# Another order of the steps in the first attention block and its tail, in a kernel of two attention and mixture-of-experts blocks

**Trace summary.** One profiled execution on the slowest core, in us unless ns is written; L12 is line 12 of the kernel. 1 busy time (PEld: TensorE's weight loads), 2 busy tenths in 40 slices (PEclk: granted clock), 3 DMA queues, 4 the chain that ended last, 5 costly groups with the idle time before them and its releaser, 6 DMA issues.

```text
span 305.3 us, 5311 instructions
## 1 busy us (share of the span) xinstructions
PE 233.5 (76%) x1952; PEld 189.1 (62%) x1952; DVE 157.4 (52%) x503; ACT 115.9 (38%) x202; POOL 142.6 (47%) x203
## 2 busy tenths in 40 slices
PE   2867799998934489999944888899987169999900
PEld 1746666666623368999943665565555159999900
DVE  3987446476575454434114864468885122343206
ACT  4033646865402025343400177976612004424200
POOL 6734800971543721656571300880667611655640
PEclk9999999999975559999995899999998758999965
DMA  7999980200100144100015910200001161001115
GB/s 235 303 238 389 241 186 2 70 3 0 37 17 18 45 116 117 32 20 25 24 46 171 369 83 2 69 2 2 26 28 36 35 177 42 27 28 34 31 46 173
DMA packets 26962, 27.07 MB, mean 89 GB/s; under 512 B 3208, under 2 KB 23987, under 8 KB 26677
## 3 DMA queue, kind: packets, MB, share of 16 engines
q1 hardware_dynamic: 23941, 21.64, 25.4%
q0 software_dynamic: 2560, 4.08, 4.1%
q10 hardware_dynamic: 432, 0.98, 0.9%
HBM read 16.82 MB, written 10.79 MB: 90 GB/s over the span
## 4 chain that ended last, share of the span: by engine, by line
PE 53%; DVE 18%; issue 7%; DMA 7%; ACT 6%; POOL 6%; POOLq 1%; SPq 0%; DVEq 0%; ACTq 0%
PE ps L1442 14%; PE ps L1431 11%; PE ps L1224 6%; PE ps L1201 5%; PE ps L1156 3%; DVE stats L793 2%; PE ps L1207 2%; POOL sent L527 2%; DMA xres<-x 2%; DMA xe<-back 2%; PE ps L1176 2%; ACT probT L669 2%; PE ps L1418 2%; DMA sent<-hidk,slotu 2%; DVE norm L1030 1%
## 5 line engine op out<-in xcount | busy, mean ns | idle before, releaser
L573 POOL DMA_INDIRECT back<-probT,pairu x48 | 46.4, 968 | 35.2 <-DVE probT L1001 15.3
L1442 PE MATMUL ps<-w,hT 128*128 128x128 f32 (+1 forms) x384 | 45.0, 274 | 0.0
L1442 PEld LDWEIGHTS ps<-w,hT 128*128 128x128 f32 (+1 forms) x384 | 44.2, 183 | 0.0
L1156 PE MATMUL ps<-blank,identr 128*128 128x256 f32 x90 | 29.6, 492 | 17.8 <-DMA sent<-hidk,slotu 9.1
L669 ACT ACTIVATE probT<-ps 77x1024 f32<-77x1024 f32 x32 | 32.6, 1020 | 24.7 <-PE ps L1207 16.8
L527 POOL DMA_INDIRECT sent<-hidk,slotu x32 | 31.9, 998 | 18.4 <-issue 9.2
L542 POOL TENSOR_TENSOR w1lo<-hT,w1hi 128x256 fp32r<-128x256 f32 x32 | 23.7, 746 | 34.8 <-ACT w1hi L642 32.7
L814 DVE TENSOR_REDUCE peak<-ps 128x8 fp32r<-128x616 f32 x32 | 25.4, 794 | 23.1 <-PE ps L1176 22.9
L1156 PEld LDWEIGHTS ps<-blank,identr 128*128 128x128 f32 x90 | 21.6, 250 | 22.8 <-issue 10.1
L1201 PE MATMUL ps<-qst,kst 100*78 100x256 f32 x128 | 29.2, 300 | 4.1 <-ACT qst L652 3.4
L706 ACT ACTIVATE hT<-ps 128x321 f32<-128x321 f32 x32 | 14.1, 441 | 34.5 <-PE ps L1431 34.3
(11 more groups left out here) (166 smaller groups left out, 450.7 us busy)
## 6 DMA issues: line engine op xcount, KB each, us to landing
sent<-blank SPq DMA_DIRECT2D x16, 193.5 KB, 8.2
xe<-sent SPq DMA_DIRECT2D x16, 193.5 KB, 4.0
back<-blank SPq DMA_DIRECT2D x16, 128.0 KB, 5.0
hT<-w1b SPq DMA_DIRECT2D x4, 512.0 KB, 6.8
w<-w2b SPq DMA_DIRECT2D x1, 2048.0 KB, 13.5
xe<-back SPq DMA_DIRECT2D x8, 256.0 KB, 3.7
hT<-w1d SPq DMA_DIRECT2D x4, 512.0 KB, 5.8
w<-w2d SPq DMA_DIRECT2D x1, 2048.0 KB, 11.8
```

Of the source, the lines that this page charges most:

```text
L573: pool.indirect_dma_start(back[m], bass.IndirectOffsetOnAxis(ap=pairu[0:n, e, c:c + 1], axis=0), ye[0:n, e, c, :], None, bounds_check=NPAI ...
L1156: pe.matmul(ps[:, bank, 0:GQ], ident, blank[:, 0:2, 0:D], start=True, stop=True)
L1442: last = pe.matmul(ps[0:n, 6 + k % 2, c * P:(c + 1) * P], hT[:, e % 2, f, c * P:c * P + n], w2[:, e, f, :], start=(f == 0), stop=(f == FC ...
```

**Timings so far.**

| what | value |
|---|---|
| time, median of 3 runs | 307.46 us (307.01 to 312.3) |
| the profiled execution: its time, its span | 307.01 us, 305.3 us |
| TensorE busy | 233.5 us (76%) |
| VectorE busy | 157.4 us (52%) |
| GpSimd busy | 142.6 us (47%) |
| ScalarE busy | 115.9 us (38%) |
| 60 to 80 us (attention loop): TensorE busy, granted clock | 17.93 us, 1.00 |
| 80 to 100 us (tail): TensorE busy, granted clock | 11.17 us, 0.69 |
| 100 to 110 us (tail): TensorE busy, granted clock | 4.87 us, 0.50 |

**Task.**

```python
x = x + xattn0(layernorm(x), ctx)      # rope, bias by distance, softmax, out, gate:
#   gate = sigmoid(att @ Wgate.T + b);  gate * att + (1 - gate) * residual
x = x + ffn0(layernorm(x))             # top 2 of 8 by logits, softmax of the two,
#   sum of w_k * (silu(h @ W1[e] + b1) @ W2[e] + b2)
x = x + xattn1(layernorm(x), ctx)
x = x + ffn1(layernorm(x))             # as above without biases, capacity 321, plus a residual
```

**Patch.** Delays are now given for each group. In the first block the early groups' steps come one to two units sooner (on TensorE, `project` of groups 0 to 2 and the first groups' `logits` stand ahead of the maxima in a unit), the loop ends with the last unit of attention, and what remains goes by one list, TAIL, that every engine follows for its own steps. In that list group 3's division (`attended`) no longer stands behind group 1's slots, and group 2's `choose` stands between that division and group 3's gated output. GpSimd sends group 0 in the loop and groups 1, 2, 3 after it. The low parts of the first experts' weights are made at turns 4, 5, 6, 9 in place of 6, 7, 8, 9. Group 3's router results go to another PSUM bank (BS + 1 in place of BR), so that its turn waits for the end of the maxima and not for group 2's slots. In the second block, GpSimd's last addition (`residual` of group 3) comes after the last send.

```diff
-PE_STEPS = [dict(project=4, turn=8, logits=9, ranks=10, next_context=8, next_parts=10, next_keys=11,
-                 turn3=6, logits3=8, ranks3=9),
+PE_STEPS = [dict(project=(3.5, 3.5, 3.5, 0), turn=(6, 6, 0, 0), logits=(6.5, 6.5, 0, 0), ranks=(9, 8, 0, 0)),
...
-DVE_STEPS = [dict(attended=5, projected3=6, residual3=6, hidden3=8, projected=7, residual=7, hidden=9,
-                  choose=11, slots=12, next_context=12, next_parts=13, next_keys=14, choose3=10, slots3=11),
+DVE_STEPS = [dict(attended=(4, 4, 4, 0), projected=(6, 6, 6, 0), residual=(6, 6, 6, 0), hidden=(7, 7, 0, 0),
+                  choose=(9, 8, 0, 0), slots=(11, 10, 0, 0)),
...
-ACT_STEPS = [dict(tanh3=4, tanh=5, copies=8, turned=8),
+ACT_STEPS = [dict(tanh=(4, 4, 4, 0), copies=(8, 8, 0, 0), turned=(6, 6, 0, 0)),
...
-POOL_STEPS = [dict(deviation=9, residual=12, send=14),
-              dict(deviation=5, residual=7, send=10)]
+POOL_STEPS = [dict(deviation=(6, 6, 0, 0), send=(11, 0, 0, 0)),
+              dict(deviation=(5, 5, 5, 5), residual=(7, 7, 7, 0), send=(10, 10, 10, 10))]
+TAIL = [("hidden", 2), ("numden", 3), ("turn", 2), ("attended", 3), ("turned", 2), ("logits", 2), ("copies", 2), ("project", 3),
+        ("choose", 2), ("tanh", 3), ("ranks", 2), ("projected", 3), ("residual", 3), ("slots", 2), ("hidden", 3),
+        ("turn", 3), ("turned", 3), ("logits", 3), ("copies", 3), ("choose", 3), ("next_context", 3), ("ranks", 3),
+        ("slots", 3), ("next_parts", 3), ("next_keys", 3)]
...
-WEIGHT_TURNS = [[6, 7, 8, 9], [3, 4, 5, 6]]
+WEIGHT_TURNS = [[4, 5, 6, 9], [3, 4, 5, 6]]
...
+        def routing_bank(m, g):
+            return BS + 1 if m == 0 and g == GROUPS - 1 else BR
...
             route(0)
+            deviations(of_group(2))
+            send(0, 1)
+            deviations(of_group(3))
+            send(0, 2)
+            send(0, 3)
             give_back(0)
...
             route(1)
+            residual(GROUPS - 1)
             give_back(1)
...
             def turn(m, g):
                 pe.wait_ge(s_hid[m], g + 1)
-                if g >= 1:
+                if routing_bank(m, g) != BR:
+                    pe.wait_ge(s_peak[m], UNITS)
+                elif g >= 1:
                     pe.wait_ge(s_slot[m], g)
...
+                    for name, g in due(PE_STEPS[a], u - 0.5):
+                        steps[name](a, g)
                     if u + 1 < UNITS:
                         maxima(a, u + 1)
...
+                for name, g in TAIL if a == 0 else ():
+                    if name in steps:
+                        steps[name](0, g)
```

More of the change, by code:

```diff
@@ L64 @@
 W_NAMES = ["q0", "q0p", "k0", "k0p", "v0", "out0", "gate0", "q1", "k1", "v1", "o1"]
-PE_STEPS = [dict(project=4, turn=8, logits=9, ranks=10, next_context=8, next_parts=10, next_keys=11,
-                 turn3=6, logits3=8, ranks3=9),
-            dict(project=4, turn=7, logits=7, ranks=9)]
-DVE_STEPS = [dict(attended=5, projected3=6, residual3=6, hidden3=8, projected=7, residual=7, hidden=9,
-                  choose=11, slots=12, next_context=12, next_parts=13, next_keys=14, choose3=10, slots3=11),
-             dict(attended=5, residual=7, hidden=8, choose=10, slots=11)]
-ACT_STEPS = [dict(tanh3=4, tanh=5, copies=8, turned=8),
-             dict(copies=9, turned=7)]
-POOL_STEPS = [dict(deviation=9, residual=12, send=14),
-              dict(deviation=5, residual=7, send=10)]
+PE_STEPS = [dict(project=(3.5, 3.5, 3.5, 0), turn=(6, 6, 0, 0), logits=(6.5, 6.5, 0, 0), ranks=(9, 8, 0, 0)),
+            dict(project=(4, 4, 4, 4), turn=(7, 7, 7, 7), logits=(7, 7, 7, 7), ranks=(9, 9, 9, 9))]
+DVE_STEPS = [dict(attended=(4, 4, 4, 0), projected=(6, 6, 6, 0), residual=(6, 6, 6, 0), hidden=(7, 7, 0, 0),
+                  choose=(9, 8, 0, 0), slots=(11, 10, 0, 0)),
+             dict(attended=(5, 5, 5, 5), residual=(7, 7, 7, 7), hidden=(8, 8, 8, 8), choose=(10, 10, 10, 10),
+                  slots=(11, 11, 11, 11))]
+ACT_STEPS = [dict(tanh=(4, 4, 4, 0), copies=(8, 8, 0, 0), turned=(6, 6, 0, 0)),
+             dict(copies=(9, 9, 9, 9), turned=(7, 7, 7, 7))]
+POOL_STEPS = [dict(deviation=(6, 6, 0, 0), send=(11, 0, 0, 0)),
[4 more added lines that the diff above has]
+        ("slots", 3), ("next_parts", 3), ("next_keys", 3)]
 PE_QUERIES = [[(-1, "tokens", 0), (-1, "queries", 0), (-1, "keys", 0), (-1, "tokens", 1), (-1, "tokens", 2),
@@ L112, in due, with turns @@
 def due(steps, u):
[L114 to L120, removed]
+    for name, delays in steps.items():
+        for g in range(GROUPS):
+            if delays[g] and u == UG * g + UG - 1 + delays[g]:
+                yield name, g
+def turns(steps):
+    return int(max(delay + UG * g + UG - 1 for delays in steps.values() for g, delay in enumerate(delays))) + 1
 def bias_factors():
@@ L548, in route @@
             def route(m):
-                for u in range(UNITS + max(POOL_STEPS[m].values())):
+                for u in range(turns(POOL_STEPS[m])):
                     if u in WEIGHT_TURNS[m]:
@@ L653, in maxima, with numden_out @@
                    .then_inc(s_pkTsb[a], 1)
+            def numden_out(a, g):
+                act.wait_ge(s_pv[a], UG * (g + 1))
+                if g >= 1:
+                    act.wait_ge(s_att[a], g)
+                act.copy(numden, ps[:, BND, :].rearrange("p (i t) -> p i t", i=2)).then_inc(s_nd[a], 1)
             def attention(a, u):
@@ L659, in attention @@
                 if rest == UG - 1 and 0 <= g < GROUPS:
-                    act.wait_ge(s_pv[a], UG * (g + 1))
-                    if g >= 1:
-                        act.wait_ge(s_att[a], g)
-                    act.copy(numden, ps[:, BND, :].rearrange("p (i t) -> p i t", i=2)).then_inc(s_nd[a], 1)
+                    numden_out(a, g)
                 if u < UNITS:
@@ L688, in turned @@
                 b, at = divmod(g, GROUPS // B)
-                act.copy(inT[:, b, GQ * at:GQ * at + GQ], ps[:, BR, 0:GQ]).then_inc(s_hTsb[m], 1)
+                act.copy(inT[:, b, GQ * at:GQ * at + GQ], ps[:, routing_bank(m, g), 0:GQ]).then_inc(s_hTsb[m], 1)
             def weights(m):
@@ L693, in weights @@
                 act.activation(wexp[:], wdif[:], ACT.Exp).then_inc(s_wexp[m], 1)
-            steps = dict(tanh=tanh, copies=copies, turned=turned)
+            steps = dict(numden=numden_out, tanh=tanh, copies=copies, turned=turned)
             def experts(m):
@@ L753, in _ @@
                 load_table(ACT.Exp, 2 + a)
-                for u in range(UNITS + max(ACT_STEPS[a].values())):
+                for u in range(UNITS + AHEAD if a == 0 else turns(ACT_STEPS[a])):
                     query_steps(a, u)
@@ L761, in _ @@
                 if a == 0:
+                    for name, g in TAIL:
+                        if name in steps:
+                            steps[name](0, g)
                     keys_out(1)
@@ L864, in choose @@
                 dve.wait_ge(s_log[m], g + 1)
-                lp = ps[:, BR, 0:GT * E].rearrange("p (t e) -> p t e", t=GT)
+                lp = ps[:, routing_bank(m, g), 0:GT * E].rearrange("p (t e) -> p t e", t=GT)
                 if m == 0:
@@ L890, in slots @@
                 dve.wait_ge(s_rank[m], g + 1)
-                rp = ps[:, BR, P:P + GT * E].rearrange("p (t e) -> p t e", t=GT)
+                rp = ps[:, routing_bank(m, g), P:P + GT * E].rearrange("p (t e) -> p t e", t=GT)
                 link(dve.tensor_tensor(ranked[:, s], pick[:, s], rp.unsqueeze(2).broadcast_to([P, GT, K2, E]), ALU.mult))
@@ L899, in slots @@
                 if m == 0 and g == GROUPS - 1:
-                    link(dve.tensor_reduce(most[:], ps[:, BR, 2 * P:2 * P + E], AX.X, ALU.max))
+                    link(dve.tensor_reduce(most[:], ps[:, routing_bank(m, g), 2 * P:2 * P + E], AX.X, ALU.max))
                     dve.tensor_copy(mostu[:], most[:]).then_inc(s_most, 1)
@@ L1108, in gate_weights @@
                    .then_inc(s_gate, 1)
-            for u in range(UNITS + max(DVE_STEPS[0].values())):
+            for u in range(UNITS + AHEAD):
                 attention(0, u)
@@ L1140, in _ @@
             query_steps(1, -1)
-            for u in range(UNITS + max(DVE_STEPS[1].values())):
+            for u in range(turns(DVE_STEPS[1])):
                 attention(1, u)
@@ L1257, in turn @@
                     pe.wait_ge(s_inT, 2 * GROUPS)
-                transposed(BR, lambda k: hidk[:, GT * g + k, 0, 0:D], GT).then_inc(s_hTp[m], 1)
+                transposed(routing_bank(m, g), lambda k: hidk[:, GT * g + k, 0, 0:D], GT).then_inc(s_hTp[m], 1)
             def logits(m, g):
@@ L1264, in logits @@
                     q0 = GQ * at + k * P
-                    last = pe.matmul(ps[:, BR, k * E:(k + 1) * E], inT[:, b, q0:q0 + P], router[:, m, :],
+                    last = pe.matmul(ps[:, routing_bank(m, g), k * E:(k + 1) * E], inT[:, b, q0:q0 + P], router[:, m, :],
                                      start=True, stop=True)
@@ L1274, in ranks @@
                     for s in range(t + 1):
```

(6 more changed lines are left out.)

**Effect.** Change in run time: +3.1%.

The changed kernel takes 322.03 us by the median of 12 runs (315.39 to 327.9), against 307.5 us before. The ratio to the kernel before goes by the faster runs of each kernel alone, here four of the twelve (315.39 to 318.76 us), while both profiled executions (325.02 and 324.59 us) are longer, so their times are used for what happened and the ratio for how much it cost. The ratio is 1.0306, with a 95% interval of 1.0263 to 1.0348: slower by 3%, where 304.1 us and a range up to 306.5 us were forecast.

The account below looks back on a forecast made before the run. The prediction took the end to be set by a chain through VectorE, then GpSimd's scatters, with the loop's end unchanged; the tail's two gains of 1.5 us, scatters 3 to 3.5 us sooner, gave 307.46 - 3.4 = 304.1 us, range 301.3 to 306.5.

Parts of the forecast that it names:

- the tail: First block after the loop: group 3's slots about 3 us sooner, its scatters and everything behind them 3 to 3.5 us.
- The first half: VectorE after the loop: group 3's division no longer behind group 1's slots, starting at about 86.0 us, 1.5 us sooner.
- The second half: VectorE after the loop: group 2's choice moves from behind group 3's residual into the wait for its projection, another 1.5 us.
- I expect the loop to end where it did: First block's attention loop: TensorE, busy 17.93 of 20 us, gets the same work in another order, so its end stays.
- The forecast's way to the slower side: Attention loop: moved steps make TensorE or VectorE wait, about 0.5 us in each of 12 units, 310 us; chance slower 0.06.
- The other PSUM bank for group 3: After the first block's loop: takes away a wait that ended about when the input came; no gain of its own counted.
- the moved addition in the second block: Second block, GpSimd: gives nothing, as the last group's scatters wait for the slots, not for it.

**Why the prediction was wrong.**

**The main cause.** The change slowed the kernel by 3% because TensorE was made to wait 5.96 us in the middle of the attention loop, and its granted clock fell from 1.00 (2.4 GHz) to 0.50 (1.2 GHz) in that wait and stayed there for the next 33 us of work, nearly to the end of the loop. The wait came from GpSimd's queue: the 3.12 us of the fourth piece of low weights, itself waiting for ScalarE until 64.18 us, stood ahead of a normalisation of 1 us whose input had been ready since 60.0 us. With only those two swapped in GpSimd's program the kernel took 305.38 us, 0.9937 of the time before (0.9908 to 0.9966); with the wait left in and filled with useless matmuls the clock stayed at 1.00, and it took 309.76 us.

**What was right in part: the tail.** The forecast was that group 3's slots and scatters come 3 to 3.5 us sooner: 1.5 us since the division of its sums no longer stands behind group 1's slots, and 1.5 us since group 2's choice moves into a wait. From the copy of group 3's sums to the last scatter the tail took 23.4 us before and 20.6 where the loop ran at full clock (in the kernel with the swap, and in one with useless matmuls in TensorE's wait), 2.7 us less. The 19.5 us of the changed kernel hold some clock as well: from the first matmul of group 3's projection to the activation of its result 1.83 us passed there, with the clock at 0.97 from 108 to 109 us, and 2.54 us with the swap, where it was 0.50 from 90 us on. The first half held: the division began 1.2 us after the start of the copy with the swap and 2.9 us before, so 1.7 us sooner. The second half brought 1.0 us, and by another path: from the division to group 3's normalisation 8.6 us passed with the swap and 8.7 before, since the normalisation then waited for GpSimd's deviation; sooner came the turn behind it. These are its rows in TensorE's timelines, before and with the swap:

```profile
97.94 0.66 PE L1161 MATMUL ps<-identr,hidk 128*128 128x128 f32 x2 [1.05 <-DVE slotu L898]
```

```profile
96.86 0.69 PE L1185 MATMUL ps<-identr,hidk 128*128 128x128 f32 x2 [4.25 <-DVE hidk L827]
```

Before, the turn's rows were there at 96.89 us and group 2's slots, for which it also waited, only at 97.79, a wait that the forecast had as ending about when the input came.

The whole kernel with the swap gained 0.0063 x 307 = 1.9 us (1.0 to 2.8 by the interval), less than the 3.4 forecast. In its profiled execution the tail gained 2.7 us and the loop, from its sixth unit on, 1.8 us, but the sixth unit began 3.5 us later than before, with the clock at 0.50 from 32 to 40 us, ahead of every moved step. Whether its other runs lost time there too was not tried.

**The first step that failed: "I expect the loop to end where it did".** It was argued from TensorE's load, 17.93 us busy of 20, with the same work in another order. TensorE's work was indeed the same, but the order made a new dependence late: the turn of group 0 now stood two units sooner, and three of the four pieces of weights ahead of its deviation had moved with it, the fourth not. The trace before showed how little room there was: GpSimd's low weights ran from 52.98 to 66.04 us with the deviation right behind them, and VectorE's normalisation at 67.27 us came only 1.2 us ahead of the turn at 68.48. A need moved forward by two units (some 6 us) had that much room and no more. The forecast took account of GpSimd's queue in the tail only, not in the loop.

**The second step that failed: the price of a wait.** The forecast's way to the slower side was steps moved forward that wait in the loop "for a gate or a normalisation not ready, about 0.5 us in each of 12 units", 310 us in all. It was a normalisation, but one wait of 6 us in place of twelve small ones, and the forecast priced waits at their length, with nothing for the clock. With the wait kept and filled with matmuls of no use the kernel took 309.76 us, a ratio of 1.0106 (1.0023 to 1.0188); with the wait empty the ratio was 1.0306 (1.0263 to 1.0348); with no wait 0.9937. In those ratios, times the 307 us of the kernel before, the wait cost (1.0106 - 0.9937) x 307 = 5.2 us, and the clock that fell in it (1.0306 - 1.0106) x 307 = 6.1 us, the latter uncertain by some 3 us. Less the 1.9 us that the change brings without them, that is the measured 9.4 us.

In the profiled execution the clock cost more than in the shorter runs: the sums of group 3 came at 105.00 us with the wait empty and at 90.03 with it filled, 15.0 us for 33 us at 0.50. The Trainium skill ("TensorE: Matmul & The Clock Gate", section "Terms") puts the penalty of a throttled stretch at its length times one minus the clock's share, which by an estimate is 16.5 us here; the trace agrees within 1.5 us. By each run's mean granted clock, if it is only ever 1.00 or 0.50, an execution of 315.81 us (span 314.1 us, clock 0.865) was at 0.50 for 85 us in all, and the profiled one (323.3 us, 0.837) for 105 us, some 20 us more. If that difference lies in the loop, the clock came back sooner there in the shorter runs; no profile of such a run was had, and why the clock comes back at one time or another stays open.

**What did not matter.** The other PSUM bank for group 3 and the moved addition in the second block were forecast to bring nothing of weight. No run took either one alone. With the swap group 2's slots were done at 95.75 us and group 3's turn began at 96.86, when its rows came, so the old bank would not have held it up there. From the last scatter of the first block to the end, 197.3 us before and 198.8 after, nothing was gained.

**What to carry to other kernels.**

When steps are moved forward in a software pipeline, follow each one's inputs through every engine's queue, the least busy ones too: an engine that works in order delays a 1 us operation by whatever long filler stands ahead of it and by what that filler waits for. Put the short operation that others wait for first and the filler behind it. And price a gap of several microseconds in a matmul loop by what the clock does after it, not by its length alone; where such a gap can't be closed, useless matmuls in it can be worth more than they cost.

**What the runs showed of the hardware.**

A gap of 6 us with TensorE at rest, after a loop at full clock, brought the granted clock from 1.00 to 0.50; with 13 useless matmuls in the same gap (TensorE busy 5.85 of the 6 us) it stayed at 1.00. The Trainium skill ("TensorE: Matmul & The Clock Gate", section "Why this matters for your kernels") warns of idle gaps between bursts of matmuls for that reason, and the trace agrees. What was not expected: once at 0.50 the clock stayed there although TensorE was busy by the profile, for 32.99 of the 33 us from 69 to 102 us in the first profile of the changed kernel and throughout 69 to 101 us in the second. In the first it rose to 0.95 in the window from 102 to 103 us and to 1.00 behind it, right after group 2's projection (four groups of matmuls from 99.04 us on); the same projection of group 1, at about 78 us, had not been followed by a rise. It can come back much sooner: earlier in that profile it was at 0.50 from 24 to 27 us with TensorE busy throughout, and at 0.99 in the microsecond behind. What made the difference stays open.
